# Attention stage of a three-stage decoder layer: another order of the small matmuls that share two spare PSUM banks

## What was changed

Three lists for each unit take the place of two; the items of the first list come ahead of the unit's score matmuls on TensorE. The turn of the measures ("F mT") goes to that place. The values ("A v") go from unit 4 to unit 3, ahead of the turn of the choice ("F sel"), which goes behind the weighing of unit 3. With the new list the bank of the values comes after the first half of the keys ("A k0") instead of after the choice. VectorE spreads its rounds of the choice over units 0, 1 and 2 (1, 1 and 2 rounds, instead of 2 and 2 in units 0 and 2), and does the residual and the variance between the maxima and the shift of unit 6 instead of ahead of unit 6. The unread matmuls of a piece are 12 instead of 13, in other units. The queue of SyncE stores the key parts ahead of the first spread of the queries and stores the finished rows ahead of the next load of x; GpSimd makes x plus bias ahead of the low part of the finished rows.

```diff
 SLOTS = [
-    (["F mT", "A xT"], ["A xS"]),
-    (["A q", "A k0"], []),
-    (["A k1"], []),
-    (["F sel", "A vm"], []),
-    (["A v"], []),
-    (["F aT"], ["F y"]),
-    ([], []),
-    ([], ["F x1T"]),
+    (["F mT"], ["A xT"], ["A xS"]),
+    ([], ["A q", "A k0"], []),
+    ([], ["A k1"], []),
+    ([], ["A v", "A vm"], ["F sel"]),
+    ([], [], []),
+    ([], ["F aT"], ["F y"]),
+    ([], [], []),
+    ([], [], ["F x1T"]),
 ]
-FILL = (0, 0, 1, 2, 1, 0, 4, 2)
+FILL = (0, 0, 2, 0, 4, 0, 3, 0)
 FILL_FIRST = (0, 0, 0, 0, 0, 0, 0, 3)
-ATTENTION = Plan([early + late for early, late in SLOTS])
+ATTENTION = Plan([first + early + late for first, early, late in SLOTS])
...
@@ sync: spread_queries_and_keys
                 store_part(k.q_parts, qlo, 1, q_stored)
-                wait(sp, scored, UNITS * c)
-                sp.wait_ge(q_stored, 48 * m + 48)
-                spread_parts(QS, k.q_parts, 0, 0, q_spread)
                 sp.wait_ge(hi_made, 3 * m + 3)
                 store_part(k.k_parts, khi, 0, k_stored)
                 for name in ("A k0", "A k1"):
                     b, n = spare_bank(c, name)
                     sp.wait_ge(emptied[b], n)
                 store_part(k.k_parts, klo, 1, k_stored)
+                wait(sp, scored, UNITS * c)
+                sp.wait_ge(q_stored, 48 * m + 48)
+                spread_parts(QS, k.q_parts, 0, 0, q_spread)
                 spread_parts(QS, k.q_parts, 1, 1, q_spread)
...
+                if c >= 1:
+                    store(c - 1)
                 if c + 3 < NCH:
                     sp.wait_ge(xb_made, c + 2)
                     load(c + 3, (c + 3) % 2)
-                if c >= 1:
-                    store(c - 1)
...
@@ gpsimd
-                    pool.wait_ge(hi_kept, c)
-                    chunk = bass.ds((c - 1) * CW, CW)
-                    pool.tensor_tensor(XTl[:, chunk], x1T[:], XTh[:, chunk].bitcast(F32), ALU.subtract
-                                       ).then_inc(lo_kept, 1)
                 if prepare:
...
                     pool.tensor_tensor(xb[:, n], xin[:, n], bias, ALU.add).then_inc(xb_made, 1)
+                if finish:
+                    pool.wait_ge(hi_kept, c)
+                    chunk = bass.ds((c - 1) * CW, CW)
+                    pool.tensor_tensor(XTl[:, chunk], x1T[:], XTh[:, chunk].bitcast(F32), ALU.subtract
+                                       ).then_inc(lo_kept, 1)
...
@@ tensor
                 for u in range(UNITS):
+                    first, early, late = (ATTENTION.now(u, prepare, finish, part) for part in SLOTS[u])
+                    for name in first:
+                        item(name)
                     if scores and FILL_FIRST[u]:
                         fill(u, FILL_FIRST[u])
...
-                    early, late = (ATTENTION.now(u, prepare, finish, part) for part in SLOTS[u])
                     for name in early:
...
@@ scalar
-                    early, late = (ATTENTION.now(u, prepare, finish, part) for part in SLOTS[u])
+                    _, early, late = (ATTENTION.now(u, prepare, finish, part) for part in SLOTS[u])
...
@@ vector
-                def unit(u):
+                def unit(u, between=None):
...
                     own.add(dve.tensor_reduce(sm[:, :, :, 0], s[:, :, :, L:L + NS], X_AXIS, ALU.max))
+                    if between is not None:
+                        between()
                     own.settle()
...
+                def finish_rows():
+                    residual()
+                    variance()
+
                 for u in range(UNITS):
-                    if finish and u == 6:
-                        residual()
-                        variance()
                     if scores:
-                        unit(u)
+                        unit(u, finish_rows if finish and u == 6 else None)
+                    elif finish and u == 6:
+                        finish_rows()
                     if finish and u == 0:
                         take_measures()
-                        choose(0, 2)
+                        choose(0, 1)
+                    if finish and u == 1:
+                        choose(1, 2)
```

## The computation

```python
Q = proj(Wq, bq); K = proj(Wk, bk); V = proj(Wv, bv)          # 16 heads of 8
K_sample = K[:, :, sample_idx, :]                             # 35 samples, with repeats
QK_s = einsum('bhld,bhsd->bhls', Q, K_sample) * scale
M = QK_s.max(axis=-1) - QK_s.mean(axis=-1)                    # a measure for each query
_, top_idx = top_k(M, U)                                      # 25 of the 64 queries
attn = softmax(einsum('bhud,bhld->bhul', Q_red, K) * scale)
out = broadcast_to(V.mean(axis=2, keepdims=True), ...)        # the queries that are not chosen
out = out.at[bi, hi, top_idx].set(einsum('bhul,bhld->bhud', attn, V))
x = layernorm(x + out @ Wo + bo)
```

## Baseline

| | |
|---|---|
| median of 3 runs | 1365.19 us (1362.37 to 1366.26) |
| the profiled execution | 1365.11 us, its span 1363.3 us |
| TensorE matmul busy | 1198.2 us, 88% |
| VectorE busy | 1013.7 us, 74% |
| ScalarE busy | 711.0 us, 52% |
| GpSimd busy | 461.0 us, 34% |

### One profiled run, no edit

The page is one execution under the profiler, slowest core; times in us unless marked ns, Lnnn a source line. Parts: engine busy times, 40 slices in busy tenths (PEclk is TensorE's granted clock), DMA queues, the critical chain, the costliest instruction groups (busy, mean ns, idle before and its releaser), DMA issues. The chain is left out here.

```text
span 1363.3 us, 26824 instructions
## 1 busy us (share of the span) xinstructions
PE 1198.2 (88%) x9330; PEld 896.4 (66%) x9330; DVE 1013.7 (74%) x2624; ACT 711.0 (52%) x1378; POOL 461.0 (34%) x421
## 2 busy tenths in 40 slices
PE   2788888888888888399999999999977999999996
PEld 1566666665655666277777777777755877777774
DVE  1566776777777767378888888888855888988896
ACT  1445555555555554245555555555544566666654
POOL 1001221111111111156656665666551233323332
PEclk8777777778788878599999999999997999999998
DMA  3434344444444441143333333423205544445451
GB/s 85 110 85 96 96 96 101 102 108 96 100 102 108 102 94 35 47 141 95 117 107 116 94 120 104 117 93 120 97 30 128 140 136 134 137 132 138 133 137 33
DMA packets 116405, 141.84 MB, mean 104 GB/s; under 512 B 33072, under 2 KB 69808, under 8 KB 116272
## 3 DMA queue, kind: packets, MB, share of 16 engines
q1 hardware_dynamic: 116272, 140.14, 38.9%
HBM read 113.80 MB, written 26.28 MB: 103 GB/s over the span
## 5 line engine op out<-in xcount | busy, mean ns | idle before, releaser
L895 POOL TENSOR_TENSOR hl<-hg,hh 128x512 fp32r<-128x512 f32 x176 | 235.8, 1350 | 173.1 <-ACT hh L993 172.4
L993 ACT CAST hh<-hg 128x512 fp32r<-128x512 f32 x256 | 158.3, 618 | 182.9 <-DVE hg L1060 182.8
L1060 DVE SCALAR_TENSOR_TENSOR hg<-psH,gs 128x512 f32<-128x512 f32 x256 | 175.1, 685 | 57.5 <-PE psH L957 50.8
L565 ACT COPY PT<-psP 128x512 f32<-128x512 f32 x128 | 74.6, 583 | 139.7 <-PE psP L462 139.7
L1343 ACT ACTIVATE sg<-psgate 128x512 f32<-128x512 f32 x144 | 85.7, 595 | 86.6 <-PE psup L1304 83.2
L334 POOL TENSOR_TENSOR rstd<-vare,minus_half 128x4 f32<-128x4 f32 x16 | 16.3, 1018 | 338.2 <-DVE vare L710 338.2
L1389 DVE TENSOR_TENSOR tu<-sg,cwb 128x512 f32<-128x512 f32 x128 | 93.8, 733 | 42.3 <-issue 24.0
L1283 POOL TENSOR_TENSOR hl<-hg,hh 128x512 fp32r<-128x512 f32 x48 | 66.6, 1387 | 163.0 <-ACT hh L1350 161.1
L955 PE MATMUL psH<-XTh,Winh 128*128 128x512 f32 x256 | 109.9, 429 | 0.0
L462 PE MATMUL psP<-ident,PR 128*128 128x128 f32 x512 | 93.2, 312 | 16.8 <-ACT PR L571 15.0
L476 PEld LDWEIGHTS psO<-VB,PT 128*64 128x64 f32 x2048 | 83.5, 159 | 35.2 <-issue 30.6
(11 more groups left out here) (183 smaller groups left out, 2762.4 us busy)
## 6 DMA issues: line engine op xcount, KB each, us to landing
gs<-gate_rows SPq DMA_DIRECT2D x128, 256.0 KB, 4.1
cwb<-cw_rows SPq DMA_DIRECT2D x256, 128.0 KB, 3.1
KS<-k_parts SPq DMA_DIRECT2D x128, 100.0 KB, 4.4
QS<-q_parts SPq DMA_DIRECT2D x128, 64.0 KB, 2.5
xr<-x_rows SPq DMA_DIRECT2D x32, 256.0 KB, 2.7
xin<-in_x SPq DMA_DIRECT2D x32, 128.0 KB, 3.5
q_parts<-qhi SPq DMA_DIRECT2D x32, 128.0 KB, 2.2
att<-vm_rows SPq DMA_DIRECT2D x32, 128.0 KB, 3.1
```

The lines of the kernel that those rows point to most:

```text
L895: pool.tensor_tensor(hl[:, u % 4], hg[:, u % 4], hh[:, u % 4].bitcast(F32), ALU.subtract).then_inc(lo_made["gpsimd"], 1)
L993: act.copy(hh[:, u % 4], hg[:, u % 4]).then_inc(hi_made, 1)
L1060: stt(hg[:, u % 4], psH[g % HELD][:], 0.0, gs[:, u // 2], ALU.max, ALU.mult).then_inc(gated, 1)
```

## Expected

TensorE, busiest in the attention stage, was taken as paced by its wait at the values: 2.16 us stop plus 3.6 us clock, 5.8 together, less 1.8 for new waits; four microseconds in 14 pieces make 56 us, giving 1309 us (1285 to 1345).

## Timing with the edit

Change in run time: -5.2%.

The changed kernel takes 1290.8 us (median of four runs, 1284.5 to 1302.8); the kernel before took 1363.8 us beside it. The ratio is 0.948, 95% interval 0.940 to 0.956: faster, by 73 us. The profiled execution took 1285.7 us, at the fast end; the one before took 1365.1 us.

What follows compares the result with a forecast made beforehand.

Steps and rivals of the forecast that it cites:

- The stop: Attention stage: TensorE's wait at the values' matmuls for the bank VectorE frees after the choice; 2.16 us a piece would go.
- The clock: Attention stage, behind the values' wait: if the granted clock stays up, matmuls shrink from 9.6 to about 6.0 us, saving 3.6.
- the slow stretch: The 10.4 us right behind the values' wait in a piece, at granted clock 0.51, holding 9.6 us of matmuls.
- the condition that the clock stays up: Proviso for the 3.6 us of matmul time saved a piece: no fall to the lower level once the values' wait goes.
- the idle time: TensorE's waits in an attention piece: 2.16 us goes at the values, with 1.8 us taken off for waits that arise.
- new waits: Attention pieces: 1.8 us taken off for the choice's turn needing ScalarE's copy of the values and transposes perhaps awaiting the head mix.
- the attention transposes waiting for the mixing: Attention stage: the head mix may become what TensorE's attention transposes wait for; part of the 1.8 us taken off a piece.
- The slower rival: TensorE stands as long at the attention transposes, the clock falls there, choice's wait adds about 1 us: about 1380 us; slower 0.08.
- the unread matmuls and the other moves: Changed places of unread matmuls and other moves off TensorE: should cost or bring little; no size given.

## Looking back

### Why the prediction was right, and the gain larger than forecast

**The main cause.** The kernel became faster because the values' matmuls come ahead of the choice's turn: they no longer take the spare bank that VectorE frees only after the choice, and the choice's turn comes after them. With this reordering alone the kernel took 1301 us, against 1364 us before and 1291 us with the whole change; with the whole change except this part it took 1364 us, ratio 1.001 (0.998 to 1.004). The order gives 63 of the 73 us alone, and the rest of the change gives nothing without it. What is argued, not shown, is the share of each of the two items. Before, TensorE waited 2.0 us a piece at the values and 0.82 us at the choice's turn. With the old order and everything else changed, the values waited only 0.5 us a piece on average, with unread matmuls in front of them, and the time was still 1364 us; in one piece there, at 144 us, the clock fell behind the choice's turn.

**The stop, as predicted, and what hung on it.** TensorE's wait of 2.0 us in each piece at the values has gone. The prediction took it as 2.16 us of its sum and mentioned that the residual (the adding of x to the projected output) is late for the same reason, without counting that. VectorE stood idle for 98 us before the 16 residuals, 37 us with the values alone moved, and 4 us after the whole change; what of the time this idleness cost was not measured. TensorE's idle time in a piece fell from 4.56 to 2.83 us, on average.

**The clock, as predicted on average, by another distribution.** The prediction said that the slow stretch follows the stop and that 3.6 us of matmul time in a piece would come back. TensorE's busy time per piece fell from 27.85 to 24.31 us, 3.5 us. But it is a mean of two kinds: six of twelve pieces run at a granted clock of 1.00 with 23.0 us of matmuls, 4.9 us less than before with one unread matmul fewer, and the others still have a stretch at the lower level and 24.5 to 26.2 us. Also, the piece from which the prediction read the slow stretch was one of the milder ones: its clock was 0.84, most pieces before had 0.79. So the condition that the clock stays up held for half of the pieces, the price was larger than read, and that the two cancel to 3.5 us is luck. The section "What's actually happening" of the Trainium skill's "TensorE: Matmul & The Clock Gate" puts it as "the default state is throttled, and activity releases the throttle"; the traces agree where the clock falls: 1.00 in the stop of the kernel before and 0.51 behind it.

**The clock is a price of its own.** With the stop left in place and unread matmuls at it and at the two next waits, a piece with the clock at 1.00 took 29.75 us; most pieces before took 32.47 us with the clock at 0.79, and a piece of the changed kernel at 1.00 takes 25.69 us. The clock is worth 2.7 us there, what the unread matmuls cost included, and the rest 4.1 us, which is more than the stop of 2.16 us itself; in that kernel VectorE still waited 75 us for the 16 residuals. The choice's turn, the other small moves of the change and the 18 more unread matmuls are in these 4.1 us too.

**The step that was mis-sized: the idle time.** The prediction counted the stop as the only wait that goes and set 1.8 us a piece for new waits against it, a figure without a row behind it, so that only 0.36 us of idle time would be saved; 1.7 us was. The new waits came in about that size, 1.75 us in all, but by luck: 1.1 us for the key rows, 0.45 us for the choice's turn behind the values' copy, and 0.19 us for the projection behind the copy of the turned attention rows. Only the choice's turn had been named. The other one named, the attention transposes waiting for the mixing, is not there, and the wait for the key rows does not show with the unread matmuls put back, so it belongs to their new places. What the prediction left out is that older waits shrink or go with the stop: before, the choice's turn waited 0.82 us a piece for VectorE, which it no longer does; the turn of the probabilities waited 0.88 us for ScalarE and now 0.68 us, and the scores 0.49 us for VectorE and now 0.28 us. So 5.3 us a piece were saved in the profiled executions instead of 4.0, and 14 pieces of the difference are 18 us. That is most of the 23 us between 1309 us and the profiled 1286 us; the rest lies in the first and last pieces, and the median, 1291 us, is less far off, with two of the four runs slower and at a lower clock.

**The slower rival.** The prediction's strongest way to a slower time was that TensorE would stand as long at the attention transposes, waiting for the mixing, and the clock would fall there. In the middle pieces of the changed kernel no wait for the mixing shows.

**What stays open.** The prediction gave the unread matmuls and the other moves little. Between the values' move ahead of the choice's turn alone (1301 us, ratio 0.951 to 0.958) and the whole change (1291 us, 0.940 to 0.956) lie 10 us that the intervals do not resolve. With the unread matmuls back in their old units the changed kernel took 1298 us (0.947 to 0.952), and none of its middle pieces had a clock of 1.00; the mean clock of its four runs was 0.925 to 0.929, against 0.937 to 0.950. That speaks for the unread matmuls' places as the better part of the 10 us; it was not shown beyond the scatter, and the measures, the residual and the queues were not tried one by one. The values' bank and the place of the choice's turn were not tried apart either.

### What to carry to other kernels

Where buffers go to users in turn, the order of the users decides who waits for whom: look in the waits for a matmul that is released by a slow reader of a different item, and give it a buffer that was read long ago. A short stop of TensorE can cost more than its length: read, from the granted clock of the stretches behind it, the time at the lower level, and look through all other waits of the piece for those that hang on the same order. Unread matmuls in a stop can keep the clock up, but they leave the stop, and the fall can come at the next waits instead: in one stop they gained nothing, at three waits 26 us.

### What the runs showed of the hardware that was not expected

The clock fell without any long stop. With TensorE kept busy by unread matmuls through its stop of 2 us at the values, the clock stayed at 1.00 there and fell some 13 us later to 0.50, where the longest waits had been 1.37 and 1.01 us; in the changed kernel it fell behind 3 us in which TensorE was busy for 1.36 us, its longest wait 1.64 us; with the whole change except the new order it fell in one piece behind waits of 0.34, 0.82 and 0.36 us. The length of a wait does not sort the falls: in the changed kernel a key wait of 1.10 us had one behind it and one of 1.24 us had none. The Trainium skill's "TensorE: Matmul & The Clock Gate" tells of such a case in the section "A second HAM failure mode: psum-queue depth-cycling", where short idle times between groups of matmuls come often enough for the clock to go back and forth; these traces agree, with pieces at 1.00 and pieces at 0.87 to 0.93 side by side in one execution of the changed kernel.

The time of the changed kernel spreads with the clock: its four runs go from 1284.5 us at a mean clock of 0.950 to 1302.8 us at 0.937, where 19 runs of the kernel before stay between 1358.0 and 1367.2 us at 0.896 to 0.907.
